# A two-layer graph network on one core: a reordered setup, a merge inside the matmuls, stores cut in two

## The chip, the cores and the metric

One core of a Trainium2 chip. The metric is the device time of one execution in microseconds (us), as the median of several runs. The kernel's setup counts too. Names: TensorE (PE, matmuls), VectorE (DVE), ScalarE (ACT), GpSimd (POOL, which also issues the indirect transfers that gather rows), SP (issues transfers).

## The reference

53,125 edges (`src`, `dst`, sorted by `dst`), 3,125 nodes of 128 features.

```
deg  = segment_sum(1, dst);  dinv = rsqrt(deg)
agg  = segment_sum((x @ W)[src] * dinv[src] * dinv[dst], dst) + b        # layer 1
x    = layernorm(x + batchnorm(relu(agg)))
msg  = sum over 8 bases b of (x[src] @ weight[b]) * w_comp[etype, b]      # layer 2
msg  = msg * edge_weight
out  = layernorm(x + relu(segment_sum(msg, dst) + bias))
```

## The kernel before

Edges lie in 416 tiles of 128, in 4 groups (`TG`) of 128 tiles. Nodes lie in 25 blocks of 128, of which the last holds 53. As `dst` is sorted, a tile's targets lie in a window of 12 nodes from a base (`base_t`); a tile whose edges reach further is finished in another pass over all tiles, and the number of passes (one for these inputs) is computed on the chip from the widest tile.

*Setup.* VectorE casts `dst`, takes maximum and minimum of each tile (`max_t`, `base_t`) and subtracts the base (`rel_t`). TensorE turns columns into rows by matmuls with the identity (bases and maxima, L711) and transposes the edge arrays (L720). VectorE finds the number of passes from the row of spans (L979 to L987). Then the degrees: for each of the 48 pairs of group and window position, a count of edges for each tile. `hist_blk` (one-hot of the node's block, times the count, L1016 and L1018) and `hist_lo` (one-hot of the node within its block, 48 instructions at L1021) are multiplied by 48 matmuls (L729) into the degree of each node. `pair_starts` packs two window starts in a word (`base_two`, L1029). After the reciprocal, `Xs` = x times dinv (L1111) is split into three bf16 parts: ScalarE copies (L573), VectorE subtracts (L1122, L1126). Between these VectorE makes the tables of `src` (L1116) and of the keys (`make_keys`, L1092). TensorE transposes `Xs` and ScalarE copies it into `sum0` (L578). SP stores the three parts in `xs_dram` (L353), then loads the ids of "picked" edges (L364) and the edge types (L330). GpSimd zeroes `Y_all`, which serves as second sum (`sum0b`, L493).

*Layer 1.* 16 batches of 26 tiles. Of each batch 18 tiles are counted: VectorE makes one-hots (`one_hots`, L1060 and L1061), TensorE multiplies them (L753), ScalarE moves the counts (L607), TensorE multiplies these by the node parts (L762). Eight are gathered by GpSimd from `xs_dram` (`gather0`, L443, one transfer for each tile). The sums of 12-wide windows are added by VectorE (`add_batch`, L1082) to `sum0` and `sum0b` in turn, at starts that it loads into registers (L1035, once for two batches). The first step of TensorE (`step(0)`) counts batch 1 while it aggregates batch 0; VectorE's loop of adds begins when that step is done. At the end VectorE adds both sums in 7 instructions of four blocks (L1154), splits the picked ids (L1157), TensorE multiplies by W0 (L820), and batch statistics, layer norm and the store of x1 follow.

*Layer 2.* 26 rounds of 16 tiles; 14 of each are gathered from `x1_dram` (L526), 2 are picked with one-hot matmuls (L859). The output is stored block by block (L391), the 53 rows last.

Each engine runs its own list in the order written, and waits on counting semaphores; nothing reorders it.

Of the kernel before, what the change touches and what calls it, by code (L numbers as in the profile page):

```python
# [27 lines left out]
I32 = mybir.dt.int32  # L28
# [8 lines left out]
def gnn_kernel(nc, x, src, dst, etype, eweight, w0, b0, gamma, beta, w1, wcomp, b1, out, xs_dram, x1_dram):  # L37
# [35 lines left out]
    ADD_STEPS = 13  # L73
    assert HB == 4 * (QH - 1) + 1
# [5 lines left out]
    with ExitStack() as ctx:  # L80
# [12 lines left out]
        iota_row = sb("iota_row", [P, P], FP16)  # L93
# [21 lines left out]
        max_t = sb("max_t", [P, TG], F32)  # L115

# [53 lines left out]
        hist_lo = oh_key[:, :, :].rearrange("p s k -> p (s k)")[:, 0:ITEMS * P].rearrange("p (q n) -> p q n", n=P)  # L170
# [4 lines left out]
        hist_blk, at = inside(Y_all, 0, BF16, ITEMS, HB)  # L175
# [24 lines left out]
        node_lo, at = inside(tables, at, F32, ITEMS)  # L200
# [66 lines left out]
        s_ohw = sem("s_ohw")  # L267
        s_relw = sem("s_relw")
# [68 lines left out]
        def _(sp):  # L337
# [10 lines left out]

            words = Xparts[:, :, :, :].rearrange("p h i f -> p h (i f)").bitcast(F32)
# [10 lines left out]
            stride = RING * P  # L360
            for n, tile in enumerate(PICKS):
                e0 = tile * P
                last = e0 + (RINGS - 1) * stride
                sp.dma_start(picks_i[0:RINGS - 1, n, :], src[e0:last].rearrange("(r x) -> r x", x=stride)[:, 0:P]  # L364
                             ).then_inc(s_lpick, 16)
                sp.dma_start(picks_i[RINGS - 1:RINGS, n, :], src[last:last + P].rearrange("(r x) -> r x", r=1)
                             ).then_inc(s_lpick, 16)
                sp.dma_start(picks_i[RINGS:RINGS + 1, n, :], src[e0:e0 + P].rearrange("(r x) -> r x", r=1)
                             ).then_inc(s_lpick, 16)

            load_types(sp, 0)
# [9 lines left out]
            sp.dma_start(x1_dram[(HB - 1) * P:N, :], Xs[0:NTAIL, HB - 1, :]).then_inc(s_x1st, 16)  # L381
# [10 lines left out]
            sp.wait_ge(s_out, 16 * HB)  # L392
# [3 lines left out]
        def _(pool):  # L396
# [15 lines left out]
            g.iota(iota_row[:, :], [[1, P]], base=0, channel_multiplier=0, **imprecise)  # L412
# [79 lines left out]
            pool.wait_ge(s_xs, 6)  # L492
            g.memset(sum0b, 0.0).then_inc(s_zero, 1)  # L493
# [21 lines left out]
            pool.wait_ge(s_x1st, 16 * (X1_PARTS + 1))  # L515
# [25 lines left out]
        def _(act):  # L541
# [16 lines left out]
            act.wait_ge(s_tr, 3)  # L558
            a.copy(relw[:, :], ring_ps[0][:, 0:TILES])
            a.copy(rel[:, :], ring_ps[0][:, 0:TILES]).then_inc(s_edges, 1)  # L560
            a.copy(src_i[:, TILES:TILES + RING], ring_ps[1][:, 0:RING]).then_inc(s_edges, 1)
            a.copy(src_i[:, 0:TILES], ring_ps[1][:, 0:TILES]).then_inc(s_edges, 1)
            act.wait_ge(s_tr, 4)
            a.copy(ew[:, :], ring_ps[2][:, 0:TILES]).then_inc(s_ew, 1)

            n_pass = passes(act)
            act.wait_ge(s_histmm, n_pass * ITEMS + ITEMS)
            a.activation(dinv[:, :], misc[1][:, 0:HB], ACT.Sqrt, bias=ones[:, 0:1]).then_inc(s_deg, 1)

            for part in range(2):  # L570
                for half, hs in enumerate(halves):
                    act.wait_ge(s_xs, part * 2 + half + 1)
                    a.copy(Xp[part][:, hs, :], (Xs, Y)[part][:, hs, :]).then_inc(s_act, 1)  # L573
# [18 lines left out]


# [52 lines left out]

            def normalise(layer, to, made):

                for q in range(QH + 1):
                    if q < QH:  # L650
                        hs, cols = four(q)
                        act.wait_ge(s_fev, layer * QH + q + 1)
                        a.activation(rstd[:, hs], mv[:, hs, 1], ACT.Sqrt, bias=eps_c[:, :]).then_inc(s_froot, 1)
                    if q > 0:
# [49 lines left out]
        def _(pe):  # L704
# [3 lines left out]
            pe.wait_ge(s_tab, 1)  # L708
            for k, col in ((0, base_t), (1, max_t)):
                for g in range(TG):  # L710
                    last = t.matmul(misc[k][0:1, g * P:(g + 1) * P], col[:, g:g + 1], ident[:, :],  # L711
                                    start=True, stop=True)
            last.then_inc(s_tr, 1)

            pe.wait_ge(s_lew, 48)
            pe.sem_inc(s_histmm, ITEMS)
            for k, by_tile in enumerate((rel_t, src_t, ew_t)):
# [3 lines left out]
                last.then_inc(s_tr, 1)  # L721

# [20 lines left out]
            pe.sem_inc(s_cmm, 1)  # L743
# [606 lines left out]
```

## Time and profile before

| | |
|---|---|
| runs, median (lowest, highest of 3) | 779.77 us (779.12, 780.6) |
| the profiled execution | 780.56 us |
| its span, first to last instruction | 778.4 us |
| busy share of the span: TensorE, VectorE, ScalarE, GpSimd | 80%, 76%, 35%, 65% |
| mean granted clock of TensorE, share of full speed | 0.950 |

Busy shares are means over stages with different limits. A row of a timeline gives a start, the time from the first to the last of the grouped instructions, engine, line, operation, output and inputs, the count, and in brackets how long the engine had been idle and what ended that.

### The profile page before, as it was taken

The page shows a single profiled execution, that of the slowest core. Times are in us where ns is not written, and L with a number is a line of the kernel's source. Part 1 is how long each engine was busy: PE and PEld are TensorE (multiplying, and loading weights), DVE is VectorE, ACT ScalarE, POOL GpSimd, SP SyncE. Part 2 cuts the span into 40 slices and gives each one's busy share as a digit, 9 for nine tenths or more (in the row PEclk, how much of TensorE's full clock was granted, in tenths as well). Part 3 has the DMA queues.
Part 4 walks back from the last instruction along what each step waited for, and adds up shares of the span by engine and source line. Part 5 has one row for each costly group of instructions (what it writes and reads, how often), then busy time and mean ns, then how long its engine had stood idle before and what let it go on. Part 6 is the DMA issues. An engine that isn't in the chain of part 4 may idle for free.

```text
span 778.4 us, 17166 instructions
## 1 busy us (share of the span) xinstructions
PE 624.4 (80%) x5018; PEld 499.9 (64%) x5018; DVE 590.6 (76%) x1906; ACT 275.5 (35%) x645; POOL 508.3 (65%) x568
## 2 busy tenths in 40 slices
PE   3434999979899508999999888999999888999871
PEld 2221989969799305777667666677666666677661
DVE  4998779799795888877767777777777777777456
ACT  2045777747673593222212121221211121221205
POOL 2033777767678516777777777777777777777740
PEclk9999999989999858999999999999999999999955
DMA  5014232222221022223222222222222222232212
GB/s 146 0 61 118 79 79 77 76 64 76 62 73 41 0 86 72 66 70 78 64 68 64 67 66 65 67 72 74 65 67 67 65 67 64 67 73 57 69 25 82
DMA packets 37241, 52.53 MB, mean 67 GB/s; under 512 B 11067, under 2 KB 25026, under 8 KB 37218
## 3 DMA queue, kind: packets, MB, share of 16 engines
q0 software_dynamic: 17792, 36.47, 18.3%
q1 hardware_dynamic: 16636, 13.60, 6.0%
q10 hardware_dynamic: 2790, 2.20, 1.1%
q8 instruction: 9, 0.15, 0.1%
q14 instruction: 14, 0.11, 0.0%
HBM read 46.62 MB, written 5.60 MB: 67 GB/s over the span
## 4 chain that ended last, share of the span: by engine, by line
POOL 30%; issue 21%; DVE 19%; PE 16%; DMA 7%; ACT 3%; DVEq 2%; SPq 1%; POOLq 1%; ACTq 0%
POOL keys_room L526 30%; PE z_ps L762 7%; DMA keys_room<-x_dram,idx 6%; DVE keys_room L1061 3%; PE ring_ps L753 3%; PE misc L859 2%; DVE sum L1082 2%; PE ring_ps L886 2%; DVE oh_src L1060 2%; DVE Y L1082 1%; DVE stats L1204 1%; DVE keys_room L1021 1%; PE z_ps L900 1%; DVEq L1082 1%; DVE sum L1154 1%
## 5 line engine op out<-in xcount | busy, mean ns | idle before, releaser
L526 POOL DMA_INDIRECT keys_room<-x_dram,idx x364 | 345.4, 949 | 136.5 <-issue 127.9
L859 PE MATMUL misc<-Xparts,sum 128*128 128x384 bf16 x1300 | 230.9, 329 | 3.1 <-DVE keys_room L1231 3.1
L1222 DVE TENSOR_TENSOR sum<-misc,node_id 128x3200 bf16<-128x3200 f32 x54 | 188.1, 3485 | 15.3 <-PE misc L847 15.3
L859 PEld LDWEIGHTS misc<-Xparts,sum 128*128 128x128 bf16 x1300 | 128.6, 100 | 77.5 <-DVE keys_room L1231 4.2
L683 ACT COPY late<-ring_ps 128x384 f32<-128x384 f32 x104 | 49.8, 479 | 328.8 <-PE ring_ps L886 328.8
L886 PE MATMUL ring_ps<-room,keys_room 128*128 128x96 f32 x832 | 128.6, 283 | 41.6 <-DMA keys_room<-x_dram,idx 41.3
L762 PE MATMUL z_ps<-room,Xparts 128*128 128x216 bf16 x1200 | 153.2, 259 | 10.8 <-DVE Y L1082 10.8
L886 PEld LDWEIGHTS ring_ps<-room,keys_room 128*128 128x128 f32 x832 | 114.7, 194 | 59.8 <-DMA keys_room<-x_dram,idx 53.0
L443 POOL DMA_INDIRECT late<-xs_dram,idx x128 | 122.6, 958 | 43.3 <-issue 38.3
L607 ACT CAST room<-ring_ps 128x300 bf16<-128x300 f32 x288 | 114.4, 412 | 45.3 <-PE ring_ps L753 35.5
L762 PEld LDWEIGHTS z_ps<-room,Xparts 128*128 128x128 bf16 x1200 | 113.4, 99 | 21.9 <-DVE Y L1082 12.0
L1286 DVE TENSOR_TENSOR late<-late,z_ps 128x12 f32 x416 | 69.6, 167 | 57.8 <-PE z_ps L900 6.7
L1061 DVE TENSOR_SCALAR keys_room<-iota_keys,stage 128x300 bf16<-128x300 f16 x288 | 98.5, 343 | 0.0
L753 PE MATMUL ring_ps<-keys_room,oh_src 128*128 128x300 bf16 x288 | 83.1, 305 | 14.7 <-ACTq L594 13.6
L1060 DVE TENSOR_SCALAR oh_src<-iota_row,stage 128x128 bf16<-128x128 f16 x288 | 74.0, 257 | 26.8 <-PE ring_ps L753 26.7
L900 PE MATMUL z_ps<-late,W 128*128 128x192 f32 (+1 forms) x432 | 78.5, 338 | 1.2 <-ACT late L683 1.2
L900 PEld LDWEIGHTS z_ps<-late,W 128*128 128x128 f32 x432 | 71.4, 200 | 1.7 <-ACT late L683 0.8
L1256 DVE TENSOR_TENSOR room<-ohw,z_ps 128x768 f32<-128x768 bf16 x52 | 49.5, 953 | 20.5 <-PE ring_ps L886 20.0
L1231 DVE TENSOR_REDUCE keys_room<-misc 128x128 f32<-128x384 f32 x52 | 28.8, 554 | 32.7 <-PE misc L859 32.7
L435 POOL COPY stage<-tables 128x36 f32 (+1 forms) x18 | 6.9, 389 | 57.3 <-DVE tables L1096 43.2
L753 PEld LDWEIGHTS ring_ps<-keys_room,oh_src 128*128 128x128 bf16 x288 | 27.9, 100 | 19.5 <-ACTq L594 13.9
L587 ACT ACTIVATE oh_type<-apart,ones 128x512 bf16<-128x512 bf16 x27 | 19.5, 722 | 33.8 <-PE z_ps L870 33.7
(179 smaller groups left out, 487.4 us busy)
## 6 DMA issues: line engine op xcount, KB each, us to landing
types<-in_edge_type_dram SPq DMA_DIRECT2D x111, 64.0 KB
keys_room<-x_dram,idx POOLq DMA_INDIRECT x364, 2.5
late<-xs_dram,idx POOLq DMA_INDIRECT x128
x_dram<-Xs SPq DMA_DIRECT2D x6, 256.0 KB
out_dram<-Y SPq DMA_DIRECT2D x24, 64.0 KB
xs_dram<-Xparts SPq DMA_DIRECT2D x1, 1248.0 KB
xs_dram<-Xparts SPq DMA_DIRECT2D x1, 1056.0 KB
W<-in_L_gnn_weight_dram ACTq DMA_DIRECT2D x1, 512.0 KB, 5.5
```

The lines of the kernel that those rows point to most:

```text
L443: g.indirect_dma_start(G0w[:, q, :], None, xs_dram[:, :], bass.IndirectOffsetOnAxis(ap=idx0[:, b, j:j + 1], axis=0)).then_inc(s_g0[q], 16)
L526: g.indirect_dma_start(G[:, q, :], None, x1_dram[:, :], bass.IndirectOffsetOnAxis(ap=idx[:, b, j:j + 1], axis=0)).then_inc(s_g[q], 16)
L607: a.copy(counts[:, b, :, j * WIN:(j + 1) * WIN], ring_ps[(b * BATCH + j) % 4][:, 0:KEYS].rearrange("p (h j) -> p h j", j=WIN)).then_inc(s_ ...
L753: t.matmul(ring_ps[(b * BATCH + j) % 4][:, 0:KEYS], oh_src[:, b * BATCH + j, :], oh_key[:, b * BATCH + j, :], start=True, stop=True).then_ ...
L762: last = t.matmul(z_ps[b][:, 0:BW], Xp[q % 3][:, q // 3, :], counts[:, b, q // 3, :], start=(q == 0), stop=(q == 3 * HB - 1))
L859: last = t.matmul(misc[0][:, 0:3 * D], oh_pick[:, n, h, :], Xparts[:, h, :, :].rearrange("p c f -> p (c f)"), start=(h == 0), stop=(h == H ...
L886: t.matmul(ring_ps[q][:, at:at + K * WIN], G[:, j, :], S[:, j, :, :].rearrange("p k j -> p (k j)"), start=True, stop=True).then_inc(s_mm, 1)
L900: last = t.matmul(z_ps[bank][:, cols], W1[:, k, :], by_basis[:, k, cols], start=(k == 0), stop=(k == K - 1))
L1060: v.tensor_scalar(oh_src[:, q, :], iota_row[:, :], stage0[:, b, 1, j:j + 1], None, ALU.is_equal)
L1061: v.tensor_scalar(oh_key[:, q, :], iota_keys[:, :], stage0[:, b, 0, j:j + 1], None, ALU.is_equal).then_inc(s_oh, 1)
L1222: v.tensor_tensor(oh_pick[:, n, :, :], misc[1][:, n * P:(n + 1) * P].unsqueeze(1).to_broadcast([P, HB, P]), node_id[:, :].unsqueeze(2).to_ ...
L1286: v.tensor_tensor(sum1[:, bass.ds(at[n], WIN)], sum1[:, bass.ds(at[n], WIN)], z_ps[bank][:, j * WIN:(j + 1) * WIN], ALU.add).then_inc(s_ad ...
```

## The change

- *Setup.* The number of passes comes from `span_col`, the largest span in each partition, by one matmul and a maximum over 128. The matmuls for the base row come after the transposes of `rel_t`, and ScalarE copies the row. The 48 one-hots become 4 "wrapped" ones of 256 columns (`wrap`), of which the matmuls take shifted slices; `hist_blk` moves from `Y_all` to `late`, and its product is made by group.
- *Order.* `pair_starts`, the src tables and `make_keys` come ahead of the reciprocal. The intermediate difference lies in `late` (`diff`) instead of `Y`. `sum0b` is zeroed by VectorE as its first instruction instead of by GpSimd. SP loads types and picked ids ahead of the node store; ScalarE makes the type one-hots before the degrees, and copies transposed blocks between the parts.
- *Merge.* For the first three (`BOTH`) groups of blocks W0 is multiplied by both sums into one bank; VectorE adds the other four.
- *Picks.* Split after the batch statistics (VectorE), and turned into numbers in the layer norm (ScalarE).
- *Stores.* The 53-row stores of x1 and of the output are cut into 48 and 5 rows.

```diff
@@ SP
+            sp.wait_ge(s_pad, 3)
+            load_types(sp, 0)
...
             sp.wait_ge(s_act, 4)
             sp.wait_ge(s_xs, 5)
...
-            load_types(sp, 0)
...
-            sp.dma_start(x1_dram[(HB - 1) * P:N, :], Xs[0:NTAIL, HB - 1, :]).then_inc(s_x1st, 16)
+            for r0, r1 in ((0, NTAIL // 16 * 16), (NTAIL // 16 * 16, NTAIL)):
+                sp.dma_start(x1_dram[(HB - 1) * P + r0:(HB - 1) * P + r1, :], Xs[r0:r1, HB - 1, :]).then_inc(s_x1st, 16)
...
-                sp.dma_start(out[h * P:h * P + n, :], Y[0:n, h, :]).then_inc(s_out, 16)
+                for r0, r1 in ((0, n // 16 * 16), (n // 16 * 16, n)):
+                    if r1 > r0:
+                        sp.dma_start(out[h * P + r0:h * P + r1, :], Y[r0:r1, h, :]).then_inc(s_out, 16)
@@ GpSimd
-            pool.wait_ge(s_xs, 6)
-            g.memset(sum0b, 0.0).then_inc(s_zero, 1)
@@ TensorE
+            pe.wait_ge(s_span, 1)
+            t.matmul(misc[1][0:1, 0:P], span_col[:, :], ident[:, :], start=True, stop=True).then_inc(s_tr, 1)
...
-                    t.matmul(misc[1][:, 0:HB], hist_lo[:, q, :], hist_blk[:, q, :],
+                    t.matmul(misc[1][:, 0:HB], wrap[:, g, P - j:2 * P - j], hist_blk[:, q, :],
...
+                if q < BOTH:
+                    pe.wait_ge(s_zadd, n_pass * (2 * NB) + 4)
+                else:
+                    pe.wait_ge(s_merge, q - BOTH + 1)
...
+                last = t.matmul(some, W0[:, :], sum0[:, cols], start=True, stop=(q >= BOTH))
+                if q < BOTH:
+                    last = t.matmul(some, W0[:, :], sum0b[:, cols], start=False, stop=True)
@@ VectorE
+            v.memset(sum0b, 0.0).then_inc(s_zero, 1)
             dve.wait_ge(s_const, 1)
...
+            done(v.tensor_tensor(span_t[:, :], max_t[:, :], base_t[:, :], ALU.subtract))
+            v.tensor_reduce(span_col[:, :], span_t[:, :], AX_X, ALU.max).then_inc(s_span, 1)
...
-            v.tensor_copy(base_i[:, :], misc[0][0:1, :])
-            v.tensor_copy(base_row0[:, :], misc[0][0:1, :])
-            done(v.tensor_copy(base_row[:, :], misc[0][0:1, :]))
-            done(v.tensor_tensor(span_row[:, :], misc[1][0:1, :], base_row[:, :], ALU.subtract))
-            done(v.tensor_reduce(span_max[:, :], span_row[:, :], AX_X, ALU.max))
+            done(v.tensor_reduce(span_max[:, :], misc[1][0:1, 0:P], AX_X, ALU.max))
...
+                for g in range(TG):
+                    v.tensor_scalar(wrap[:, g, :], iota_wrap[:, :], base_lo[:, g:g + 1], None, ALU.is_equal)
...
-                for q in range(ITEMS):
-                    v.tensor_scalar(hist_lo[:, q, :], iota_row[:, :], node_lo[:, q:q + 1], None,
-                                    ALU.is_equal).then_inc(s_hist, 1)
+                for g in range(TG):
+                    part = slice(g * WIN, (g + 1) * WIN)
+                    v.tensor_tensor(hist_blk[:, part, :], hist_blk[:, part, :],
+                                    node_cnt[:, part].unsqueeze(2).to_broadcast([P, WIN, HB]),
+                                    ALU.mult).then_inc(s_hist, 1)
...
+            dve.wait_ge(s_edges, 4)
             pair_starts().then_inc(s_two, 1)
...
             dve.wait_ge(s_deg, 1)
...
-            for q in range(QH):
+            for q in range(BOTH, QH):
                 hs, cols = four(q)
                 v.tensor_tensor(sum0[:, cols], sum0[:, cols], sum0b[:, cols], ALU.add).then_inc(s_merge, 1)
```

## Rows read from the trace of the kernel before

**Rows 1.** The timeline of VectorE in the opening (start, length in us; idle before and releaser in brackets).

```profile
4.18 0.15 DVE L962 TENSOR_SCALAR part_id<-part_id 128x1 int32<-128x1 int32 x1 [4.04 <-POOL part_id L418]
...
7.86 0.17 DVE L971 TENSOR_SCALAR base_t<-base_t 128x4 f32<-128x4 f32 x1
...
16.36 0.35 DVE L984 TENSOR_SCALAR win_ends<-win_ends,span_max 1x262 f32<-1x262 f32 x1
...
18.77 0.43 DVE L995 CAST rel_half<-Xs 128x512 f16<-128x512 f32 x1 [1.26 <-issue]
...
28.81 1.41 DVE L1018 TENSOR_TENSOR Y<-Y,tables 128x1200 bf16<-128x1200 bf16 x1
30.25 7.89 DVE L1021 TENSOR_SCALAR keys_room<-iota_row,tables 128x128 bf16<-128x128 f16 x48
...
38.80 0.41 DVE L1029 SCALAR_TENSOR_TENSOR base_two<-base_row 1x256 int32<-1x256 f32 x1 [0.24 <-DVE base_t L1024]
...
51.78 3.58 DVE L1126 TENSOR_TENSOR Xparts<-Y,Xparts 128x1664 bf16<-128x1664 f32 x2
...
55.45 2.87 DVE L1061 TENSOR_SCALAR keys_room<-iota_keys,stage 128x300 bf16<-128x300 f16 x1
...
58.50 0.24 DVE L1060 TENSOR_SCALAR oh_src<-iota_row,stage 128x128 bf16<-128x128 f16 x1
...
65.17 0.24 DVE L1060 TENSOR_SCALAR oh_src<-iota_row,stage 128x128 bf16<-128x128 f16 x1
```

**Rows 2.** The timeline of SP's issuing.

```profile
53.78 0.39 SPq L353 DMA_DIRECT2D xs_dram<-Xparts  x1
```

**Rows 3.** The timeline of ScalarE in the opening.

```profile
41.40 3.14 ACT L573 CAST Xparts<-Xs 128x1664 bf16<-128x1664 f32 x2 [2.67 <-DVE Xs L1111]
...
50.05 0.59 ACT L578 COPY sum<-z_ps 128x512 f32<-128x512 f32 x1
...
67.00 0.72 ACT L584 ACTIVATE apart<-types,rel_id 128x512 bf16<-128x512 int32 x1 [12.25 <-DMA types<-in_edge_type_dram]
```

**Rows 4.** The timeline of TensorE, opening and merge.

```profile
67.83 1.18 PE L753 MATMUL ring_ps<-keys_room,oh_src 128*128 128x300 bf16 x4 [13.58 <-ACTq L594]
...
75.31 0.66 PE L762 MATMUL z_ps<-room,Xparts 128*128 128x216 bf16 x4
...
252.37 3.67 PE L820 MATMUL ring_ps<-sum,W 128*128 128x512 f32 x8 [0.73 <-DVE sum L1154]
```

**Rows 5.** The timeline of GpSimd, opening and start of layer 2.

```profile
55.43 2.81 POOL L493 MEMSET Y<- 128x3200 f32 x1 [1.67 <-DVE Xparts L1126]
...
70.00 1.22 POOL L443 DMA_INDIRECT late<-xs_dram,idx  x1 [4.05 <-ACT ohw L600]
...
79.06 0.95 POOL L443 DMA_INDIRECT late<-xs_dram,idx  x1 [0.30 <-issue]
...
289.02 1.75 POOL L526 DMA_INDIRECT keys_room<-x_dram,idx  x1 [23.73 <-issue]
...
310.40 0.94 POOL L526 DMA_INDIRECT keys_room<-x_dram,idx  x1 [2.47 <-ACT idx L689]
```

**Rows 6.** The timeline of VectorE, start of the loop and merge.

```profile
85.39 0.27 DVE L1060 TENSOR_SCALAR oh_src<-iota_row,stage 128x128 bf16<-128x128 f16 x1 [3.58 <-PE ring_ps L753]
...
251.10 4.89 DVE L1154 TENSOR_TENSOR sum<-sum,Y 128x512 f32<-128x512 f32 x7
```

**Rows 7.** Windows: length, busy (count) of PE, PEld, DVE, ACT, POOL; PEclk, DMA share, GB/s.

```profile
62.50:63.00 0.50, 0.00 (x0) 0.00 (x0) 0.50 (x4) 0.00 (x0) 0.00 (x0) 1.00 0.09 13
...
287.00:287.50 0.50, 0.00 (x0) 0.00 (x0) 0.50 (x1) 0.42 (x1) 0.00 (x0) 0.50 0.07 22
...
156.00:166.00 10.00, 5.29 (x43) 4.21 (x41) 10.00 (x67) 3.25 (x10) 4.81 (x7) 0.75 0.21 53
```

**Rows 8.** The chain of waits, last gather of layer 2: start, length, what.

```profile
746.21 3.56 DMA keys_room<-x_dram,idx
```

**Rows 9.** One line, VectorE's loads of start addresses: shortest, median, longest in ns.

```profile
L1035 DVEq TENSOR_LOAD <-base_two x8: 2074/3964/5836, 80.0 to 233.4; - x8
```

More of the change, by code:

```diff
@@ L174, in gnn_kernel @@
         oh_pick, at = inside(sum0, 0, BF16, 2, HB, P)
-        hist_blk, at = inside(Y_all, 0, BF16, ITEMS, HB)
+        hist_blk, at = inside(late, NPAD, BF16, ITEMS, HB)
+        diff = late[:, 0:NPAD].rearrange("p (h f) -> p h f", h=HB)
         rel_half = sb("rel_half", [P, TG * P], FP16)
@@ L555, in _ @@
             act.dma_start(X[0:NTAIL, HB - 1, :], x[(HB - 1) * P:N, :]).then_inc(s_lx, 16)
-            act.wait_ge(s_tr, 3)
+            act.wait_ge(s_tr, 2)
             a.copy(relw[:, :], ring_ps[0][:, 0:TILES])
             a.copy(rel[:, :], ring_ps[0][:, 0:TILES]).then_inc(s_edges, 1)
+            act.wait_ge(s_tr, 3)
+            a.copy(base_row0[:, :], misc[0][0:1, :])
+            a.copy(base_row[:, :], misc[0][0:1, :]).then_inc(s_edges, 1)
+            act.wait_ge(s_tr, 4)
             a.copy(src_i[:, TILES:TILES + RING], ring_ps[1][:, 0:RING]).then_inc(s_edges, 1)
             a.copy(src_i[:, 0:TILES], ring_ps[1][:, 0:TILES]).then_inc(s_edges, 1)
-            act.wait_ge(s_tr, 4)
+            act.wait_ge(s_tr, 5)
             a.copy(ew[:, :], ring_ps[2][:, 0:TILES]).then_inc(s_ew, 1)
[L566 to L573, printed above, removed]
-            for q in range(QH):
-                hs, cols = four(q)
-                act.wait_ge(s_xT, q + 1)
-                a.copy(sum0[:, cols], xT_ps[q % 2][:, 0:cols.stop - cols.start]).then_inc(s_xTc, 1)
             def type_one_hots(n):
@@ L591, in _, with x_transposed @@
             type_one_hots(0)
+            n_pass = passes(act)
+            act.wait_ge(s_histmm, n_pass * ITEMS + ITEMS)
+            a.activation(dinv[:, :], misc[1][:, 0:HB], ACT.Sqrt, bias=ones[:, 0:1]).then_inc(s_deg, 1)
+            def x_transposed(qs):
+                for q in qs:
+                    hs, cols = four(q)
+                    act.wait_ge(s_xT, q + 1)
+                    a.copy(sum0[:, cols], xT_ps[q % 2][:, 0:cols.stop - cols.start]).then_inc(s_xTc, 1)
+            for part in range(2):
+                for half, hs in enumerate(halves):
+                    act.wait_ge(s_xs, part * 2 + half + 1)
+                    a.copy(Xp[part][:, hs, :], (Xs, diff)[part][:, hs, :]).then_inc(s_act, 1)
+                    if part == 1:
+                        x_transposed(range(half, half + 1))
+            x_transposed(range(2, QH))
             act.sem_inc(s_cnt, 4)
@@ L653, in normalise @@
                         a.activation(rstd[:, hs], mv[:, hs, 1], ACT.Sqrt, bias=eps_c[:, :]).then_inc(s_froot, 1)
+                    if q == 0 and layer == 0:
+                        picks_as_numbers()
                     if q > 0:
@@ L706, in _, with by_edge @@
             pe.wait_ge(s_const, 1)
[L708 to L717, printed above, removed]
+            def by_edge(k, by_tile):
                 for g in range(TG):
@@ L721, in _ @@
                 last.then_inc(s_tr, 1)
+            pe.sem_inc(s_histmm, ITEMS)
+            pe.sem_inc(s_cmm, 1)
+            pe.wait_ge(s_span, 1)
+            t.matmul(misc[1][0:1, 0:P], span_col[:, :], ident[:, :], start=True, stop=True).then_inc(s_tr, 1)
+            pe.wait_ge(s_rel, 1)
+            by_edge(0, rel_t)
+            for g in range(TG):
+                last = t.matmul(misc[0][0:1, g * P:(g + 1) * P], base_t[:, g:g + 1], ident[:, :], start=True, stop=True)
+            last.then_inc(s_tr, 1)
+            pe.wait_ge(s_tab, 1)
+            by_edge(1, src_t)
+            pe.wait_ge(s_lew, 48)
+            by_edge(2, ew_t)
             n_pass = passes(pe)
```

97 lines of the change are left out of this document (52 added, 45 removed).

## The prediction

> **What bounds the kernel now.** I read three views in this order: the timelines of the opening engine by engine, the timeline of the counting loop with one window row, and the chain of waits at the two ends. All sums are made against the profiled execution, 780.56 us with a span of 778.4; the median of the runs shown, 779.77, stands 0.79 below it. A difference under 0.2% (1.6 us) could not be told from none, the runs themselves being 0.19% apart.
>
> First the order of the opening. VectorE works alone, almost without a pause, until the third bf16 part of the scaled nodes is made at 51.78+3.58 [rows 1]; SP can only issue the node store at 53.78 [rows 2]. Then two things are late together: ScalarE sits 12.25 us for the edge types, which SP issues behind that store [rows 3], so TensorE's first counting matmul comes at 67.83 and its first aggregate at 75.31 [rows 4], and GpSimd's first gather at 70.00 [rows 5]. The loop of adds on VectorE starts at 85.39 [rows 6].
>
> Second, the loop: from 85.39 to the merge at 251.10 [rows 6] it is 15 batches of 11.05 us, and a window of it has VectorE busy 10.00 of 10.00, TensorE 5.29 and GpSimd 4.81 [rows 7]. VectorE bounds it, and the change leaves its loop body alone, so what the start gains is carried through.
>
> Third, layer 2: GpSimd's gathers follow each other, but the second iteration's wait 2.47 for ScalarE's index copy at 310.40, not for the store of x1 that let the first go at 289.02 [rows 5].
>
> **The opening, step by step.** base_t is done at 7.86+0.17 = 8.03 [rows 1]. Two small instructions (subtract, max) come in, 0.17 each by that row: 8.37. Four subtracts and the cast of src, which lie in the old order too, end by about 9.7, an estimate: one surface of that size is cast in 0.43 and four quarters take twice that [rows 1]. TensorE's one matmul and a maximum over 128 replace 16 matmuls, three copies, a subtract and a maximum over 512; the new maximum lies between 0.17 (4 elements a partition) and 0.35 (262 on one) [rows 1], I take 0.27. So the comparison of window ends starts at 10.0 instead of 16.36, and rel_half, 2.41 behind it as before, at 12.4 instead of 18.77: **6.4 gained**.
>
> From rel_half to the product of node counts took 28.81-18.77 = 10.04 [rows 1]. Now one more small instruction (0.17) and four wraps of 128x256 come in: 0.164 each is the pitch of the 128x128 one-hots (7.89/48), and twice that is the other bound; I take 0.18, so 0.72. The product starts at 23.3. It is cut into four (1.41 for the whole, 0.05 more for each cut: 1.6), and the 48 one-hots, 7.89, are gone: from product to pair starts 9.99 before, 9.99-7.89+0.2 = 2.3 now. Pair starts at 25.6 instead of 38.80: **13.2 gained**. TensorE's 48 histogram matmuls were paced by VectorE at 0.164, so they take at most 7.9 from 23.7, to 31.6. They are covered by what moved ahead of the reciprocal, the src tables and keys. Were the matmuls at the dear bound, 0.6 would show; I take 0.
>
> From pair starts to the third part took 51.78-38.80 = 12.98 [rows 1] with tables, reciprocal, scaling, difference and keys in it. The same instructions in another order take the same 12.98, to 38.6, but ScalarE's copies (1.57 each [rows 3]) now stand directly between VectorE's two passes, with one copy of a transposed block between them; I add 0.6, with 0 and 2.5 as bounds. The third part starts at 39.2 and ends at 42.8 instead of 55.36. GpSimd's two stage copies wait for a semaphore that VectorE sets only there; one is 0.25 to 1.9 late, inside VectorE's later slack.
>
> The node store is issued at 41.2 instead of 53.78. Its last 53 rows lie on one DMA engine (share 0.09 at 62.50 to 63.00 [rows 7]); they ended by 64.0, which is 10.2 after issue, so now 51.4. The signal to GpSimd then takes 1.5: in layer 2 the like tail ends at 287.50 [rows 7] and the gather starts at 289.02 [rows 5]. GpSimd's first gather: 52.9 instead of 70.00. Eight gathers are issued, the last 79.06-70.00 = 9.06 later [rows 5], at 62.0; it lands 3.56 behind its issue [rows 8], at 65.5. TensorE's last groups of that batch and the handover are two groups of about 0.66 [rows 4]: VectorE's loop starts at 66.8 instead of 85.39. **18.6 gained**.
>
> The three other things that must be there by then. (a) TensorE: types now come early, so it waits for the third part and for the copies of transposed blocks. ScalarE begins when half the nodes are scaled (38.6-3.6 for the difference, less 1.8 for a half: 33.2) and has four copies of 1.57 and seven of 0.59 to make [rows 3], 10.4, with waits for VectorE between them: I take 46. Counting took 75.31-67.83 = 7.5, so the first step starts at about 53 and, at its old length of 10.08 (75.31 to 85.39), ends at 63.6. (b) VectorE's one-hots: GpSimd's memset, 2.81 at 55.43, and the one-hot that took 2.87 beside it [rows 1, 5] are gone; 18 pairs took 65.17-58.50 = 6.67, so three batches end at 42.8+0.3+20.0 = 63.1, and the loads of start addresses add 2.07 [rows 9]: 65.2. (c) GpSimd: as above, 66.8. GpSimd is last by 1.6.
>
> The memset on VectorE is put before its first wait, in time in which it stood idle 4.04 [rows 1]. A like surface takes 2.81 on GpSimd [rows 5]; started at 0.6 it ends before 4.18. Cost 0; the other bound is its whole length, if the two engines shut each other out as they did at 55.45 [rows 1]. The Trainium skill (SBUF — State Buffer, Who interferes with whom) says the pair of ports that both engines share is locked for a whole instruction, but that a VectorE instruction with at most one SBUF input and outside the two-port modes does not take part; the 2.87 row agrees with the lock, and no run here shows a VectorE memset. By its one element a cycle (VectorE: DVE Perf Modes, Zero memsets) an estimate is 3200/0.96 = 3.3 us, which ends at 3.9: the sum would be the same.
>
> SP's ten early issues (types, picks) have nothing queued behind them but the store at 41.2. Cost 0; bound 1, if they hold up the loads of X.
>
> **The merge.** VectorE's seven adds take 4.89, 0.70 each [rows 6]; three leave, at most 2.1 gained. In their place TensorE has 11 matmuls instead of 8 records in 3.67 for four [rows 4], so 0.9 for each extra one of 512 columns. TensorE is free at 252.4, having waited on the merge; with two matmuls for each of three blocks it hands the fourth over at about 258.4, and the fifth VectorE step would follow at 260.1 instead of 260.8. I take **0.6**, with -1.2 (TensorE dearer) and +2.1 as bounds. The pick splits, 0.5 for both, move behind the statistics, and ScalarE does its part while it waits for the next statistics: 0.1 at most.
>
> **The stores.** x1: its tail ends earlier, but at 310.40 GpSimd waits for ScalarE anyway: 0; bound 1.2. Output: 53 rows of 512 bytes at the 22 GB/s of one engine [rows 7] are 1.2 us at the very end; 48 rows on sixteen engines and 5 on one leave 0.2, and one more issue costs 0.4 [rows 2]. **0.7 gained**, 0 to 1.0.
>
> Sum: 18.6+0.6+0.7 = 19.9; 780.56-19.9 = 760.7, and the median 0.79 below, **759.9**.
>
> **Rivals.** *R1, gathers not last.* If the tail or the landing is shorter than in [rows 7, 8], VectorE's one-hots and address loads bind: start between 63.1 and 65.2, 1.6 to 3.7 more gained, 756 to 758.3. For it: only 1.6 lies between. Against: each gather keeps its 1.25 us.
>
> *R2, the memset shuts out GpSimd.* Then all constants come up to 2.8 late and the opening with them: 762.7. For it the 2.87 row; against it, the one-hot there has an SBUF input, the memset none.
>
> *R3, the address loads change price.* They take 2.07 on one turn and 5.84 on the next [rows 9], for no reason that a row shows. The new tiles ahead of it move the table in memory. Eight loads all dear would cost up to 15, all cheap give as much: 745 to 775.
>
> *R4, slower.* Now TensorE waits inside step 0 for eight gathers. In the loop the granted clock was 0.75 over 156 to 166 [rows 7], that is half of it at 1.2 GHz and half at 2.4. Had the loop's steps all of their 10.08 at 1.2 GHz, each would take 20.2 and pass VectorE's 11.05 by 9.1: from three such steps on the 19.9 is gone, and with all 15 the time is about 896. Against: in that window TensorE was still at 5.29 of 10, and recovered.
>
> *R5, the same in the first step only:* 53+20.2 = 73.2 against 66.8, up to 6.4 lost, 760 to 766.3; 764 taken.
>
> **The numbers.** Forecast 0.60 (its own range 757 to 763), R1 0.12, R2 0.10, R5 0.10, R3 0.04, R4 0.04. The range 754.5 to 766 holds all but R3 and R4 and a few of the ends. Faster by over 0.2%: all but R4 and 0.01 of the far end of R3, 0.95; same 0.01; slower 0.04.
>
> **What would show it.** Right: rel_half near 12.4, pair starts near 25.6, no one-hot L1021 any more, node store near 41.2, ScalarE's types row without its 12 us, gather 0 near 52.9, loop start near 66.8, the same 166 us to the merge, L1154 with four adds, a last store of 5 rows. Wrong: a DVE start after 4.2 us (R2), gather 0 waiting for something other than the store, a loop longer than 166, granted clock under 1.00 in 60 to 90, or a merge where TensorE is waited for longer than the three adds were.

## The result, and the profile after

The changed kernel takes 761.08 us (median of 4 runs, 759.09 to 762.27) against 780.18 for the kernel before in the same set of runs: ratio 0.9753, 95% interval 0.9732 to 0.9773, 19.1 us less. The forecast was 759.9, the range 754.5 to 766. The profiled execution is the fastest of the four, 759.09 us with a span of 757.1; with its span 21.3 shorter than before it gains more than the median does. The experiments look for the reason.

The opening first: VectorE's timeline in the kernel after. It answers to [rows 1].

```profile
1.46 2.73 DVE L994 MEMSET Y<- 128x3200 f32 x1 [1.32 <-PEq L1371]
4.33 0.15 DVE L996 TENSOR_SCALAR part_id<-part_id 128x1 int32<-128x1 int32 x1
...
9.33 0.27 DVE L1015 TENSOR_REDUCE span_max<-misc 1x1 f32<-1x128 f32 x1
...
12.04 0.43 DVE L1027 CAST rel_half<-Xs 128x512 f16<-128x512 f32 x1 [1.26 <-issue]
...
20.82 0.87 DVE L1050 TENSOR_SCALAR keys_room<-iota_wrap,base_lo 128x256 bf16<-128x256 f16 x4
21.61 1.40 DVE L1051 TENSOR_TENSOR late<-tables,iota_blk 128x1200 bf16<-128x1200 f32 x1
23.04 1.61 DVE L1055 TENSOR_TENSOR late<-late,tables 128x300 bf16<-128x300 bf16 x4
...
25.31 0.41 DVE L1065 SCALAR_TENSOR_TENSOR base_two<-base_row 1x256 int32<-1x256 f32 x1 [0.24 <-DVE base_t L1060]
...
38.61 3.62 DVE L1162 TENSOR_TENSOR Xparts<-late,Xparts 128x1664 bf16<-128x1664 f32 x2
...
66.47 0.26 DVE L1096 TENSOR_SCALAR oh_src<-iota_wrap,stage 128x128 bf16<-128x128 f16 x1 [3.19 <-PE ring_ps L780]
```

rel_half starts at 12.04 instead of 18.77, the pair starts come at 25.31 instead of 38.80, the third part is done at 42.23 instead of 55.36, and the loop of adds starts at 66.47 instead of 85.39: 18.92 gained, 18.6 forecast. The zeroing ends at 4.19. The first useful instruction is 0.15 late (4.33 instead of 4.18), but not through the zeroing. It needs `part_id`, the last constant that GpSimd makes, and ahead of that GpSimd now makes a ramp of 256 columns instead of 128. GpSimd's rows, before and then after:

```profile
2.85 0.24 POOL L412 IOTA iota_row<- 128x128 f16 x1
...
4.02 0.12 POOL L418 IOTA part_id<- 128x1 int32 x1
```

```profile
2.85 0.36 POOL L424 IOTA iota_wrap<- 128x256 f16 x1
...
4.17 0.12 POOL L430 IOTA part_id<- 128x1 int32 x1
```

With the zeroing back on GpSimd (e4 below) that instruction starts at 4.33 as well. The 0.15 does not last: the row of `base_t` comes at 7.74, where it came at 7.86 before.

Next SP, ScalarE, TensorE and GpSimd in that stretch, one line or two from each engine's timeline.

```profile
40.60 0.39 SPq L374 DMA_DIRECT2D xs_dram<-Xparts  x1
...
18.14 0.72 ACT L584 ACTIVATE apart<-types,rel_id 128x512 bf16<-128x512 int32 x1
...
23.57 1.65 PE L757 MATMUL misc<-late,keys_room 128*128 128x25 bf16 x48 [8.07 <-DVE late L1055]
...
52.78 0.25 POOL L447 COPY stage<-tables 128x36 f32 x1 [10.32 <-DVE keys_room L1097]
53.73 1.24 POOL L455 DMA_INDIRECT late<-xs_dram,idx  x1 [0.71 <-issue]
...
62.86 0.95 POOL L455 DMA_INDIRECT late<-xs_dram,idx  x1 [0.30 <-issue]
```

ScalarE's edge types come at 18.14 with no wait, where they had cost 12.25 [rows 3]. The 48 histogram matmuls, which VectorE had paced at 0.164 each, take 1.65 together. The first gather is issued at 53.73, the eighth at 62.86. The node store's tail ends shortly ahead of the stage copy at 52.78, as two windows show (columns as in [rows 7]):

```profile
52.00:52.50 0.50, 0.50 (x6) 0.47 (x7) 0.50 (x4) 0.42 (x2) 0.00 (x0) 1.00 0.06 21
52.50:53.00 0.50, 0.50 (x7) 0.47 (x6) 0.50 (x5) 0.37 (x1) 0.22 (x1) 1.00 0.00 0
```

Who is last at the loop's start is told by the chain of waits (start, length, what):

```profile
59.11 0.94 POOL late L455
60.05 0.30 issue
60.35 3.71 DMA late<-xs_dram,idx
64.11 0.23 PE misc L798 x3
64.34 0.26 PE ring_ps L780
64.59 0.37 PE z_ps L789 x4
```

It is a gather: the sixth lands 3.71 after its issue, and TensorE runs from there to the end of its step. When the loop starts, VectorE has been idle for 3.19.

The merge, VectorE's rows and then TensorE's first multiplication by W0 [rows 4, 6]:

```profile
232.78 2.38 DVE L1190 TENSOR_TENSOR sum<-sum,Y 128x512 f32<-128x512 f32 x4
235.89 0.69 DVE L1199 TENSOR_TENSOR Y<-ring_ps,Xs 128x512 f32<-128x512 f32 x1 [0.73 <-PE ring_ps L853]
237.57 0.69 DVE L1199 TENSOR_TENSOR Y<-ring_ps,Xs 128x512 f32<-128x512 f32 x1 [0.99 <-PE ring_ps L853]
...
239.29 0.69 DVE L1199 TENSOR_TENSOR Y<-ring_ps,Xs 128x512 f32<-128x512 f32 x1 [0.43 <-PE ring_ps L853]
...
245.18 0.34 DVE L1206 BATCH_NORM_AGGREGATE bn_mv<-stats 128x2 f32<-128x42 f32 x1
245.44 0.83 DVE L1209 TENSOR_SCALAR picks_hl<-picks_i 27x256 int32<-27x256 int32 x2
```

```profile
233.77 1.12 PE L851 MATMUL ring_ps<-sum,W 128*128 128x512 f32 x2 [0.81 <-ACT Xs L644]
```

VectorE's three adds are gone, but it waits 0.73, 0.99 and 0.43 for TensorE instead. TensorE in turn starts 0.99 behind the first add, because it waits for ScalarE's copies of the dinv rows (`Xs`, L644). From the first add to the aggregate of the statistics it is 12.40, where it was 13.26.

Where the 21.3 of the profiled execution lie, from starts of rows of both timelines: 18.92 at the loop's start, 18.32 at the first add of the merge (the loop took 166.31 instead of 165.71), 18.02 at the fifteenth gather of layer 2 (292.38 against 310.40), 17.90 at its last gather (728.31 against 746.21), 21.3 at the end. So 0.6 is lost in the loop, 0.86 gained in the merge, and 1.16 lost from the aggregate to the fifteenth gather; 3.4 come in the last 29 us, in which the change touches only a store.

### The profile page after: what moved, and what is told of

Its sections match the earlier page's. It is cut to its first block, busy times and chain, and to the rows that moved or that the text cites. A ratio compares the mean times of both kernels' runs of the same rounds, so it can differ in the third digit from the quotient of the medians.

```text
span 757.1 us, 17080 instructions
## 1 busy us (share of the span) xinstructions
PE 619.8 (82%) x5018; PEld 494.7 (65%) x5018; DVE 581.2 (77%) x1862; ACT 276.1 (36%) x647; POOL 503.2 (66%) x567
## 4 chain that ended last, share of the span: by engine, by line
POOL 33%; issue 21%; DVE 19%; PE 12%; DMA 9%; ACT 3%; DVEq 1%; POOLq 1%; ACTq 0%; SPq 0%
POOL keys_room L536 32%; DMA keys_room<-x_dram,idx 8%; PE z_ps L789 5%; DVE keys_room L1097 5%; DVE oh_src L1096 3%; PE misc L892 2%; DVE sum L1118 2%; PE ring_ps L919 2%; PE ring_ps L780 1%; DVE stats L1240 1%; DVE Y L1118 1%; DMA late<-xs_dram,idx 1%; DVEq L1118 1%; POOL late L455 1%; PE ring_ps L835 1%
## 5 line engine op out<-in xcount | busy, mean ns | idle before, releaser
L1096 DVE TENSOR_SCALAR oh_src<-iota_wrap,stage 128x128 bf16<-128x128 f16 x288 | 73.0, 253 | 22.5 <-PE ring_ps L780 16.8
L933 PE MATMUL z_ps<-late,W 128*128 128x192 f32 (+1 forms) x432 | 76.8, 333 | 2.3 <-DVE late L1322 1.8
L933 PEld LDWEIGHTS z_ps<-late,W 128*128 128x128 f32 x432 | 69.7, 195 | 2.7 <-DVE late L1322 1.9
L1267 DVE TENSOR_REDUCE keys_room<-misc 128x128 f32<-128x384 f32 x52 | 28.8, 554 | 33.7 <-PE misc L892 33.7
L447 POOL COPY stage<-tables 128x36 f32 (+1 forms) x18 | 5.1, 291 | 49.1 <-DVEq L1165 33.7
```

Source lines behind the costliest of these rows:

```text
L933: last = t.matmul(z_ps[bank][:, cols], W1[:, k, :], by_basis[:, k, cols], start=(k == 0), stop=(k == K - 1))
L1096: v.tensor_scalar(oh_src[:, q, :], iota_row[:, :], stage0[:, b, 1, j:j + 1], None, ALU.is_equal)
```

## The experiments

Each kernel was timed beside the kernel before. Unless said otherwise the edit is made to the changed kernel.

| run | median, us | before, us | ratio | 95% interval |
|---|---|---|---|---|
| changed kernel, first set | 761.08 | 780.18 | 0.9753 | 0.9732 to 0.9773 |
| e0_after_again | 762.20 | 779.62 | 0.9769 | 0.9755 to 0.9784 |
| e1_loads_early (edit of before) | 774.52 | 780.47 | 0.9928 | 0.9908 to 0.9947 |
| e2_one_hots_48 | 767.40 | 780.47 | 0.9831 | 0.9812 to 0.9850 |
| e3_tables_between | 761.40 | 780.47 | 0.9760 | 0.9739 to 0.9780 |
| e4_zero_on_gpsimd | 760.89 | 780.28 | 0.9759 | 0.9740 to 0.9778 |
| e5_merge_vector | 762.32 | 779.62 | 0.9777 | 0.9759 to 0.9795 |
| e6_stores_whole | 762.36 | 779.62 | 0.9778 | 0.9765 to 0.9791 |
| e7_node_store_split | 758.84 | 780.47 | 0.9726 | 0.9710 to 0.9743 |
| e8_busy_last_round | 761.75 | 779.62 | 0.9772 | 0.9758 to 0.9785 |
| e9_busy_last_round_less | 762.13 | 780.28 | 0.9771 | 0.9755 to 0.9788 |
| e10_busy_ahead_of_layer_2 | 760.53 | 780.28 | 0.9758 | 0.9740 to 0.9776 |
| e11_split_both_2_busy | 757.91 | 780.28 | 0.9726 | 0.9707 to 0.9745 |

**What the opening is made of.** Theory: VectorE's opening passes on one for one through the node store to the gathers, and the gathers are last. Rivals: the wait for the edge types was the loss; one-hots or TensorE are last.

The early loads alone, put into the kernel before (the six loads of picked ids move with the types):

```diff
+            sp.wait_ge(s_pad, 3)
+            load_types(sp, 0)
...
             words = Xparts[:, :, :, :].rearrange("p h i f -> p h (i f)").bitcast(F32)
...
-            load_types(sp, 0)
```

> The kernel before with one part of the change: SP loads the edge types and the picked ids ahead of the node store. Theory (several things come late together, and the eight gathers last): ScalarE is free at 54.75, but VectorE's first one-hots still stand behind GpSimd's memset until 65.6, so TensorE's first step starts near 66 and would end near 76; GpSimd's first gather, behind the node store and a stage copy at 65.69, comes near 66.3, the eighth near 75.4, and the loop of adds starts near 79 to 80 instead of 85.39. Gain 5.3 to 6.4, time about 774. Rival (the wait for the types was the whole loss, TensorE sat 13.58 for it): gain 9 or more, time 771 or less. Third (hidden anyway): under 1.

Measured: 5.95 less. From VectorE's and GpSimd's timelines of that run:

```profile
67.36 1.19 POOL L444 DMA_INDIRECT late<-xs_dram,idx  x1 [0.63 <-issue]
...
80.32 0.25 DVE L1061 TENSOR_SCALAR oh_src<-iota_row,stage 128x128 bf16<-128x128 f16 x1 [1.12 <-PE ring_ps L754]
```

The loop starts 5.07 earlier. The 12 us wait on ScalarE, the most striking row of the profile before, was worth less than half of its length: behind it stood the store and eight gathers.

The 48 one-hots back, with `hist_blk`'s product in one piece again:

```diff
-                for g in range(TG):
-                    v.tensor_scalar(wrap[:, g, :], iota_wrap[:, :], base_lo[:, g:g + 1], None, ALU.is_equal)
...
+                for q in range(ITEMS):
+                    v.tensor_scalar(hist_lo[:, q, :], iota_row[:, :], node_lo[:, q:q + 1], None,
+                                    ALU.is_equal).then_inc(s_hist, 1)
```

> The changed kernel with the 48 one-hots in place of the four wrapped ones. Theory (VectorE's opening passes on one for one, through the node store and the gathers): 7.89 for the one-hots less 0.87 for the wraps and 0.2 for the divided product makes the node store, the first gather and the loop start 6.6 to 7.0 later: loop near 73.2, time 6.8 above the changed kernel, about 768. Rival (VectorE's opening is partly hidden by another engine): less than 4 above.

Measured: 767.40, 5.2 to 6.3 above the two medians of the changed kernel. The steps, from SP, GpSimd and VectorE:

```profile
47.21 0.39 SPq L375 DMA_DIRECT2D xs_dram<-Xparts  x1
...
60.57 1.21 POOL L456 DMA_INDIRECT late<-xs_dram,idx  x1 [0.72 <-issue]
...
73.23 0.26 DVE L1093 TENSOR_SCALAR oh_src<-iota_wrap,stage 128x128 bf16<-128x128 f16 x1 [3.17 <-PE ring_ps L780]
```

Store, first gather and loop start come 6.61, 6.84 and 6.76 later than in the kernel after. One for one holds.

The tables and keys back between the subtractions:

```diff
             dve.wait_ge(s_edges, 4)
             pair_starts().then_inc(s_two, 1)
-            done(v.tensor_scalar(int_a[:, :], src_i[:, 0:TILES], 127, None, ALU.bitwise_and))
...
-            make_keys()
             dve.wait_ge(s_deg, 1)
...
+            done(v.tensor_scalar(int_a[:, :], src_i[:, 0:TILES], 127, None, ALU.bitwise_and))
...
             for half, hs in enumerate(halves):
                 dve.wait_ge(s_act, half + 1)
...
+            make_keys()
```

> The changed kernel with the src tables and the keys back in their old place between the two subtractions. Theory (the move is only an order: the same instructions on VectorE; the histogram matmuls, no longer paced by one-hots, are through in 1.7 and need no cover): the third part is done within 0.4 of 42.2, loop start within 0.5 of 66.5, time the same within 0.5. Rival (the move brings the store forward, because ScalarE's copies start later without it or TensorE's matmuls show): 2 to 5 slower.

Measured: 761.40, within the scatter. The node store goes out at 40.19 (40.60 after), the loop starts at 66.55. This reordering is worth nothing.

The zeroing back on GpSimd:

```diff
-            v.memset(sum0b, 0.0).then_inc(s_zero, 1)
...
+            pool.wait_ge(s_xs, 6)
+            g.memset(sum0b, 0.0).then_inc(s_zero, 1)
```

> The changed kernel with the second sum zeroed by GpSimd again, behind the third part of the nodes. Theory (at the loop's start the gathers are last and VectorE has about 3 to spare): VectorE's second one-hot takes 2.8 again and its third batch ends 2.5 later, near 65.7, still before the gathers; loop start within 0.5 of 66.5, time the same within 1. Rival (VectorE's one-hots are last): 2.5 slower.

Measured: 760.89, no difference. The stall is back, as VectorE's timeline shows: the first two one-hots, started 0.17 apart, end together some 2.5 late. It is swallowed by VectorE's wait at the loop's start, which shrinks from 3.19 to 1.32:

```profile
42.62 2.77 DVE L1097 TENSOR_SCALAR oh_src<-iota_wrap,stage 128x128 bf16<-128x128 f16 x1 [0.21 <-POOL stage L447]
42.79 2.69 DVE L1098 TENSOR_SCALAR keys_room<-iota_keys,stage 128x300 bf16<-128x300 f16 x1
...
67.43 0.40 DVE L1097 TENSOR_SCALAR oh_src<-iota_wrap,stage 128x128 bf16<-128x128 f16 x1 [1.32 <-PE ring_ps L782]
```

The node store's tail cut as well, which the change had left whole:

```diff
-            sp.dma_start(xs_dram[(HB - 1) * P:N, :], words[0:NTAIL, HB - 1, :]).then_inc(s_xsst, 16)
+            for r0, r1 in ((0, NTAIL // 16 * 16), (NTAIL // 16 * 16, NTAIL)):
+                sp.dma_start(xs_dram[(HB - 1) * P + r0:(HB - 1) * P + r1, :], words[r0:r1, HB - 1, :]).then_inc(s_xsst, 16)
...
-                pool.wait_ge(s_xsst, 48)
+                pool.wait_ge(s_xsst, 64)
```

> The changed kernel with the node store's 53-row tail cut into 48 and 5 rows as well. Theory (gathers are last at the loop's start): the tail on one DMA engine ends near 51.0 instead of 52.4, the first gather starts near 52.3 instead of 53.73 and the loop near 65.1 instead of 66.47: 1.4 faster, about 759.6. Rival (VectorE's one-hots and address loads or TensorE's step bind by then): the loop starts at 66 or later, gain under 0.5.

Measured: 758.84, which is 2.2 and 3.4 below the two medians of the changed kernel: ratio 0.9726 against 0.9753 and 0.9769 (the interval lies clear of that of e0 and overlaps that of the first set). The first gather comes at 51.74 instead of 53.73. The loop of the profiled execution, though, starts at 65.81, 0.66 earlier and not 1.4. The windows (columns as in [rows 7]) say why; the first is of the kernel after, the second of this one.

```profile
60.00:65.00 5.00, 2.45 (x29) 1.75 (x29) 3.29 (x17) 1.31 (x4) 3.92 (x6) 1.00 0.30 83
```

```profile
60.00:65.00 5.00, 3.32 (x30) 2.53 (x30) 3.33 (x17) 1.31 (x4) 3.92 (x6) 0.69 0.28 79
```

The granted clock is 0.69 here: between two gathers TensorE had waited 1.68, and then four of its aggregates took 0.93 instead of 0.53. That is the prediction's R5. It is not this edit's doing: among the nine profiles whose node store is whole (the kernel after, again, and e3 to e6, e8 to e10) it is 12.74 and 12.86 from the first gather to the loop where the clock of 60 to 70 is 1.00, 13.06 to 13.47 where it is 0.83, and 13.78 to 14.18 where it is 0.66. Here it is 14.07, and 12.77 at 1.00 in e11 below, which has the same split and starts the loop 1.7 earlier than the kernel after.

Of the 2.4 that this profile is ahead of the kernel after at the last gather, only that 0.66 lies at the loop's start. The loop is 0.7 shorter (165.59) and the start of layer 2 some 1.1, and the edit touches neither. So the earlier loop is shown, and with it a part of the lower median; that all of it is the split's is not.

**The merge.** All adds back on VectorE:

```diff
-    BOTH = 3
+    BOTH = 0
```

> The changed kernel with all seven adds of the merge on VectorE (none of W0's matmuls takes both sums). Theory: from the first add to the statistics it takes 12.8 instead of 12.4, 0.4 slower in all, less than the runs scatter. Rival (the double matmuls gain all three adds): 2.1 slower. Other rival (TensorE is the dearer): faster by up to 1.

Measured: 762.32, no difference that the runs can tell. In the trace the stretch from the first add (235.33) to the aggregate (247.92) is 12.59 against 12.40. That stretch is a poor measure, though: with the merge's code unchanged it is 11.55 in e8, 11.66 in e6 and 12.76 in e2, as VectorE leaves the loop earlier or later than ScalarE has its copies ready. From TensorE's first multiplication by W0 to the aggregate it is 11.41 or 11.42 in all ten profiles with `BOTH = 3`, 11.69 here, 10.89 in e11 below with `BOTH = 2`, and 11.99 in the two with the merge of before (before, e1). So the double matmuls of three groups gain 0.3, and of two groups 0.8. The other 0.67 of the 0.86 is no matter of the double matmuls: the pick splits (0.50 for both) moved behind the aggregate, and TensorE starts 0.90 behind the first add instead of 1.27.

**The stores.** Both 53-row stores whole again:

```diff
-            for r0, r1 in ((0, NTAIL // 16 * 16), (NTAIL // 16 * 16, NTAIL)):
+            for r0, r1 in ((0, NTAIL),):
...
-                for r0, r1 in ((0, n // 16 * 16), (n // 16 * 16, n)):
+                for r0, r1 in ((0, n),):
...
```

> The changed kernel with the 53-row stores of x1 and of the output whole again. Theory: from ScalarE's last piece of the output to the end 0.8 longer, 3.5 instead of 2.7; the first gather of layer 2 1.2 later, the fifteenth not: 0.8 slower in all. Rival (x1's store counts): 2.0 slower.

Measured: 762.36, 0.2 to 1.3 above the changed kernel's medians. ScalarE's last pieces end at 758.85 and the span at 762.4, 3.55 later; in the kernel after these are 754.37 and 757.1, 2.7. The windows show a DMA share of 0.07, about one of the sixteen engines, and below them the same place of the kernel after:

```profile
760.50:761.00 0.50, 0.00 (x0) 0.00 (x0) 0.00 (x0) 0.00 (x0) 0.00 (x0) 0.50 0.07 22
761.00:761.50 0.50, 0.00 (x0) 0.00 (x0) 0.00 (x0) 0.00 (x0) 0.00 (x0) 0.50 0.07 23
```

```profile
756.00:756.50 0.50, 0.00 (x0) 0.00 (x0) 0.00 (x0) 0.00 (x0) 0.00 (x0) 0.50 0.18 45
756.50:757.00 0.50, 0.00 (x0) 0.00 (x0) 0.00 (x0) 0.00 (x0) 0.00 (x0) 0.50 0.00 0
```

x1's store brings the first gather of layer 2 forward by 1.2 (23.84 instead of 25.07 behind the aggregate) and the fifteenth not (47.2 and 47.3): worth nothing.

**Where the last 3.4 came from.** The changed kernel, unedited:

> The changed kernel once more, beside the kernel before and the three below. The stretch from GpSimd's last gather to the end took 32.2 in the profile of before and 28.8 in that of after. Theory (0.8 of it is the split store, the rest is TensorE's clock, which happened to be high at the end of that one execution): over 30 here unless the granted clock is high there, and the median stays near 761. Rival (the change shortened the end by 3.4): 28.8 again at any clock.

Measured: 762.20. From the last gather to the end it is 31.5 here, with the same code that took 28.8. The 16 matmuls through the bases are the row that differs; first from the kernel after, then from this run, from the run below, and from the kernel before.

```profile
732.79 2.02 PE L933 MATMUL z_ps<-late,W 128*128 128x96 f32 x16 [0.57 <-ACT late L704]
```

```profile
733.79 3.73 PE L933 MATMUL z_ps<-late,W 128*128 128x96 f32 x16 [0.57 <-ACT late L704]
```

```profile
736.03 2.02 PE L939 MATMUL z_ps<-late,W 128*128 128x96 f32 x16 [0.24 <-ACT late L704]
```

```profile
751.12 3.73 PE L900 MATMUL z_ps<-late,W 128*128 128x96 f32 x16 [0.57 <-ACT late L683]
```

Before had 3.73 too. The profiled execution of the changed kernel met the full clock there (1.00 in 732 to 737), which would make it the fastest of the four; the other three were not profiled. Where the 16 take 3.73, the end takes 31.28 to 31.64 in the five profiles with the split store (e0, e2, e5, e10, e11), and 32.08 and 32.19 in the two with the whole one (e6, before). So of the 3.4 some 0.8 is the store, and the rest no merit of the change.

Keeping TensorE busy there (`busy` issues matmuls of zeros into a bank that nobody reads any more):

```diff
-                tiles_of(w, RINGS - 1, first)
+                pe.wait_ge(s_picked, (w * RINGS + RINGS - 1) * 2 + 3)
+                tiles_of(w, RINGS - 1, first, n_busy=4)
+                busy(6)
...
-                tiles_of(w, RINGS - 1, second)
+                tiles_of(w, RINGS - 1, second, n_busy=4)
+                busy(2)
```

> The changed kernel with matmuls whose results nobody reads added in the last round of layer 2: four before each wait for a gather, six and two more around the bases. Theory (TensorE waits for gathers there, its granted clock falls to half, and what follows takes 2 to 3 longer): granted clock 1.00 up to the last bases, 2.1 for their 16 matmuls in every execution, about 28.5 from the last gather to the end, median near 759, runs closer together than 3. Rival (the clock there falls whatever TensorE does, or the matmuls are in the way): no change or slower.

Measured: 761.75, no gain. The clock part is right: 1.00 in every window to 742, and 2.02 for the 16 matmuls. But the 16 start 6.59 behind the issue of the last gather (729.44), and 4.48 behind it in the kernel after: the added matmuls stand 2.1 in the way, most of the 2.7 by which the end differs between the kernel after and e0. The five runs lie 0.7 apart, those of e0 2.3.

With half as many (`n_busy=2`, `busy(3)`, no second `busy`):

> The changed kernel with fewer matmuls that nobody reads in the last round: two before each wait for a gather, three ahead of the bases. Theory (in the run with four, the clock held, but TensorE came to the last gather 2.4 late because of them): clock 1.00 and no lateness, about 28.8 from the last gather to the end, median near 759.5 against 761 to 762. Rival (the clock falls again with so little): 31.5 and no gain.

Measured: 762.13, no gain. TensorE is no longer late, and the granted clock falls: the 16 start 4.50 behind the last gather's issue, but it is 0.67 in 732 to 737, and they take 3.56. So between too few and too many nothing was found.

**The layer's start.** The stretch from the aggregate to the fifteenth gather went with the clock of the first 8 us in which TensorE works again: 46.0 to 46.6 at 0.71 to 0.78 (before, e1 to e5, e7, e9), 47.2 to 47.5 at 0.63 to 0.65 (after, e0, e6, e8). Eight matmuls in the 14 us ahead of it:

```diff
-            pe.wait_ge(s_x1p, 4)
+            for k, n in enumerate((3, 2, 1, 1)):
+                for _ in range(n):
+                    t.matmul(misc[0][:, 0:4 * D], W0[:, :], W1[:, 0:4, :].rearrange("p k f -> p (k f)"), start=True, stop=True)
+                pe.wait_ge(s_x1p, k + 1)
+            t.matmul(misc[0][:, 0:4 * D], W0[:, :], W1[:, 0:4, :].rearrange("p k f -> p (k f)"), start=True, stop=True)
```

> The changed kernel with eight matmuls that nobody reads in the 14 us in which TensorE waits for the parts of x1. Theory (the stretch from the statistics to the fifteenth gather took 46.1 to 46.6 where the granted clock of its first 8 us was 0.71 to 0.78, and 47.2 to 47.4 where it was 0.63 to 0.65): clock 0.95 or more, the first 25 matmuls on picked edges take 4.3 instead of 6.8, the stretch 44.9 to 45.5, time 2 less than the changed kernel. Rival (ScalarE or the gathers set that stretch): no change.

Measured: the first 25 matmuls on picked edges take 4.22 instead of 6.83, the first row being of the kernel after; the last row is the fifteenth gather:

```profile
275.20 6.83 PE L892 MATMUL misc<-Xparts,sum 128*128 128x384 bf16 x25
```

```profile
268.00:274.00 6.00, 4.67 (x10) 1.55 (x10) 6.00 (x5) 5.12 (x4) 3.64 (x3) 1.00 0.08 22
...
275.82 4.22 PE L892 MATMUL misc<-Xparts,sum 128*128 128x384 bf16 x25
...
275.50:283.50 8.00, 6.83 (x52) 4.14 (x53) 7.97 (x7) 2.56 (x4) 6.15 (x7) 1.00 0.35 97
...
291.12 0.94 POOL L536 DMA_INDIRECT keys_room<-x_dram,idx  x1 [2.65 <-ACT idx L710]
```

The clock is 1.00 and the stretch 45.19: the mechanism is shown. The gain in time is not: the median, 760.53, is 0.6 and 1.7 below the changed kernel's two, but the ratio, 0.9758, lies between theirs.

The split of the node store and the eight matmuls together, with two groups in place of three in the merge:

```diff
-    BOTH = 3
+    BOTH = 2
...
+            for r0, r1 in ((0, NTAIL // 16 * 16), (NTAIL // 16 * 16, NTAIL)):
...
+            for k, n in enumerate((3, 2, 1, 1)):
```

> The changed kernel with the node store's tail split, two instead of three groups of blocks whose sums W0's matmuls add, and the eight matmuls ahead of layer 2. Theory: the sum of three terms, 1.5 to 2 for the split, 0.5 for the merge (VectorE no longer waits 0.99 and 0.43 there), 2 for the clock: 757. Rival (the terms hide one another or the clock falls elsewhere instead): 759 or more.

Measured: 757.91, the lowest median, 22.4 below before; the ratio is that of the split alone, 0.9726. Its loop starts at 64.78 at full clock, its merge takes 11.88 (10.89 from the first multiplication by W0), its stretch 45.5, each as expected or nearly; the end takes 31.28 with the low clock. The sum of the small terms beyond the split is not shown in time.

## Why the prediction was right

- **The opening.** Forecast 18.6, measured 18.92. The steps up to the node store came out 0.3 to 0.6 early (12.04 for 12.4, 25.31 for 25.6, 40.60 for 41.2). From the store to the first gather it was 13.1, not 11.7. The tail moves its last bytes 11.8 after the issue (52.4), not 10.2: the 64.0 of the prediction was read from windows in which other transfers ran beside the tail, and before, too, GpSimd's stage copy behind the store came only at 65.69, 11.9 after the issue. From the tail's end to the gather, with a stage copy of 0.25 in it, it is 1.3, not 1.5. From the eighth gather to the loop it was 3.6, not 4.8. That these errors cancelled is luck; the path was right. That the gathers are last is shown by the chain, by e4 (2.5 more on VectorE cost nothing in time) and by e7 and e11 (a first gather 2.0 and 1.7 earlier starts the loop 0.66 and 1.7 earlier); R1 is out.
- **The order of tables and keys.** Costed as the same 12.98 in another order; e3 shows it at 0.
- **The zeroing.** Costed at 0, and it is 0: the 0.15 at the first instruction comes from GpSimd's wider ramp. R2 is out: GpSimd's own constants are not held up by the 2.73 of VectorE's memset (0.20 for the 128x128 ones as before). With the sum zeroed by GpSimd (2.76 at 42.59), VectorE's first two one-hots take 2.77 and 2.69. The Trainium skill (SBUF — State Buffer, Who interferes with whom) lets a VectorE instruction with at most one SBUF input run beside GpSimd unless it is in a two-port mode, and shuts one in such a mode out for the whole GpSimd instruction. The memset agrees with the first half, and the one-hots agree with the second if they run in such a mode, which no row here shows. The Trainium skill's one element a cycle (VectorE: DVE Perf Modes, Zero memsets can be issued as uint32) gave the estimate of 3.3; 2.73 was measured, and that decides.
- **The merge.** Forecast 0.6. The step to the aggregate gained 0.86, and 0.26 came back behind it (from the aggregate to the reciprocal 1.02 instead of 0.76), so 0.60 in all. That it is the number forecast is luck: the double matmuls are 0.3 of it, and the moved splits, costed at a loss of 0.1, and an earlier start of TensorE are the rest. By the prediction's own price (0.9 for each of three on top of 3.67) the fourth handover comes at 258.8, not at 258.4, which would have left some 0.3.
- **The stores.** Forecast 0.7 for the output and 0 for x1; 0.8 and 0.
- **What was missing.** The sum of 19.9 against 19.1 and 17.4 in the two sets of runs. The trace of the kernel after loses 1.16 between the aggregate and the fifteenth gather of layer 2, and e10 shows TensorE's clock as the cause there. R5 had put the clock at the first step only, at up to 6.4; it is there, at up to 1.4 from the first gather to the loop, and at two other places too. The 0.6 lost in the loop is not explained. R4 did not happen: read in tenths of the loop, the granted clock stays at 0.79 or more in all ten profiles read so. R3 did not either: the address loads take 2069 to 5828 ns as before.
- **Its signs of being wrong.** Three were met by a little without the rival that they stood for: the DVE start after 4.2 (4.33, but 4.33 in e4 too), a loop longer than 166 (166.31), and waits for TensorE in the merge longer than three adds (2.15 against 2.1, of which 0.73 lies behind ScalarE's copies).

What stays open: whether the change itself makes the low clock at the layer's start more likely (0.65, 0.63, 0.65, 0.64 in four profiles of the changed order; 0.75 to 0.78 in six others of it), or whether that is chance. Also open is the loop: over all fourteen profiles it takes 165.59 to 168.28, by its own code the same in each, and 165.71 and 165.86 in the two with the order of before.

## What to carry to other kernels

When two things are late together, the row with the longest wait says little: price what stands behind it, as the 12 us wait for edge types gave 6 when it alone was taken away. A gain upstream passes on only to the engine that is last at the next meeting point, so tell at each such point how much the others have to spare; edits for those others measure as nothing. And look at the granted clock of the rows that follow a wait before reading a difference of 2 to 3 us in one profile as an effect of the change.

## What was not expected of the hardware

TensorE's clock was at 1.2 GHz for some microseconds after waits at three places, not in every execution alike, and the same code then took 3.73 or 2.02 for 16 matmuls. Work that nobody reads, put into a wait of 14 us, had the clock at 2.4 GHz when the wait ended (granted 1.00 from 268 on, and 4.22 instead of 6.83 for what follows); put into waits for gathers of about 1 us it either came in the way (four matmuls each) or did not hold the clock (two each).
